# Reordering the opening of an eight-core channel-attention kernel, and moving two roundings of x from ScalarE to GpSimd

**Profiler page.** The page is one execution under the profiler, slowest core; times in us unless marked ns, Lnnn a source line. Parts: engine busy times, 40 slices in busy tenths (PEclk is TensorE's granted clock), DMA queues, the critical chain, the costliest instruction groups (busy, mean ns, idle before and its releaser), DMA issues.

```text
span 368.1 us, 8386 instructions; the slowest of 8 cores (366.5 to 368.1 us)
## 1 busy us (share of the span) xinstructions
PE 355.4 (97%) x2761; PEld 339.1 (92%) x2761; DVE 284.1 (77%) x567; ACT 240.1 (65%) x378; POOL 158.2 (43%) x141
## 2 busy tenths in 40 slices
PE   6799999999999999999999999999999999999991
PEld 5689899999999999999999999999999999999991
DVE  2876875687878888787888788788877978898655
ACT  4687956766758586666767666675867667475410
POOL 1244513645554434455543445555343455331442
PEclk9999999999999999999999999999999999999998
DMA  6300015146564734556273564636255452622112
GB/s 172 126 4 2 0 60 127 46 151 136 167 146 99 208 129 160 128 186 160 87 220 95 172 136 182 144 134 178 90 174 171 156 133 116 172 101 73 60 60 115
DMA packets 28556, 45.77 MB, mean 124 GB/s; under 512 B 3424, under 2 KB 20704, under 8 KB 28512
## 3 DMA queue, kind: packets, MB, share of 16 engines
q1 hardware_dynamic: 28368, 44.96, 42.0%
q10 hardware_dynamic: 144, 0.26, 0.2%
HBM read 26.07 MB, written 19.14 MB: 123 GB/s over the span
## 4 chain that ended last, share of the span: by engine, by line
PE 92%; DVE 3%; issue 1%; DMA 1%; ACT 1%; POOL 0%; POOLq 0%; DVEq 0%; SPq 0%; ACTq 0%
PE att_ps L896 60%; PE score_ps L851 16%; PE turn_ps L885 4%; PE turn_ps L887 4%; PE turn_ps L886 4%; DMA wq_sb<-wq_rep 1%; DVE neg_max L602 1%; PE turn_ps L869 1%; PE score_ps L836 1%; DVE y_sb L687 1%; PE turn_ps L870 1%; PE turn_ps L871 1%; DVE last_stats L702 0%; ACT probs L476 0%; PE turn_ps L826 0%
## 5 line engine op out<-in xcount | busy, mean ns | idle before, releaser
L896 PEld LDWEIGHTS att_ps<-values,probs 128*128 128x128 f32 x2048 | 248.1, 191 | 11.4 <-issue 0.8
L896 PE MATMUL att_ps<-values,probs 128*128 128x129 f32 x2048 | 250.1, 274 | 0.2 <-POOL values L358 0.2
L476 ACT ACTIVATE probs<-score_ps,neg_max 128x1024 f32<-128x1024 f32 x128 | 142.7, 1115 | 96.3 <-DVE neg_max L602 96.2
L602 DVE TENSOR_REDUCE neg_max<-score_ps 128x1 f32<-128x1024 f32 x128 | 155.8, 1217 | 30.0 <-PE score_ps L851 28.6
L851 PE MATMUL score_ps<-queries 96*128 96x512 f32 x256 | 86.7, 420 | 1.3 <-ACT probs L476 1.1
L365 POOL TENSOR_TENSOR y_sb<-y_sb,x_sb 128x1024 f32<-128x1024 f32 x15 | 35.4, 2363 | 83.9 <-ACT y_sb L486 83.1
L335 POOL TENSOR_TENSOR x_lo<-x_sb,x_hi 128x1024 fp32r<-128x1024 f32 x15 | 35.4, 2362 | 62.6 <-ACT x_hi L433 62.6
L342 POOL TENSOR_TENSOR vt<-vt,value_bias 128x512 f32<-128x512 f32 x32 | 40.8, 1274 | 19.6 <-ACT vt L445 19.6
L655 DVE SCALAR_TENSOR_TENSOR pre<-att_ps,col_inv,vt 128x128 f32<-128x128 f32 x128 | 37.7, 345 | 6.4 <-DVE col_inv L646 2.9
L851 PEld LDWEIGHTS score_ps<-queries 96*128 96x128 f32 x256 | 39.7, 190 | 2.6 <-issue 2.2
L358 POOL TENSOR_TENSOR values<-vt,values 128x256 f32<-128x256 f32 (+1 forms) x45 | 33.5, 758 | 8.6 <-DVE values L636 8.6
(11 more groups left out here) (82 smaller groups left out, 211.1 us busy)
## 6 DMA issues: line engine op xcount, KB each, us to landing
x_sb<-x SPq DMA_DIRECT2D x15, 512.0 KB, 4.0
out<-y_sb SPq DMA_DIRECT2D x15, 512.0 KB, 2.7
shuffle<-squares SPq DMA_DIRECT2D x14, 512.0 KB, 4.2
shuffled<-shuffle SPq DMA_DIRECT2D x56, 128.0 KB, 3.3
q_stage<-q_shuffle SPq DMA_DIRECT2D x39, 128.0 KB, 4.4
queries<-q_shuffle SPq DMA_DIRECT2D x39, 128.0 KB, 4.3
q_shuffle<-q_parts SPq DMA_DIRECT2D x13, 256.0 KB, 2.2
x_sb<-x SPq DMA_DIRECT2D x2, 256.0 KB, 3.7
```

What stands on the lines that cost most here:

```text
L476: act.activation(to, score, ACT.Exp, bias=neg_max[:, p, k:k + 1], accum_out=row_sum[:, p, k:k + 1]).then_inc(exp_done, 1)
L602: dve.tensor_reduce(neg_max[:, b % 2, k:k + 1], score_ps[:, k % 2, :], AX.X, ALU.max, negate=True).then_inc(max_done, 1)
L896: done = pe.matmul(att_ps[:, (b * NO + g) % 2, at:at + VW], probs[:, b % 2, i, j * P:(j + 1) * P], values[:, b % 2, i, :], start=(i == 0 a ...
```

**Timings so far.**

| | before |
|---|---|
| median of 3 runs | 372.48 us (369.29 to 372.73) |
| profiled execution, its own time | 369.68 us |
| its span on the slowest core | 368.1 us |
| TensorE busy | 355.4 us (97%) |
| VectorE busy | 284.1 us (77%) |
| ScalarE busy | 240.1 us (65%) |
| GpSimd busy | 158.2 us (43%) |
| TensorE on the chain that ended last | 92% |
| granted TensorE clock, mean of each core | 0.992 to 0.997 |

**Computes.**

```python
x_q = einsum('dc,bcn->bnd', wq, x)            # wq: 32 x 128
x_k = einsum('dc,bcn->bdn', wq, x)
attn = softmax(einsum('bnd,bdm->bnm', x_q, x_k), axis=-1)
attn = attn / (EPS + attn.sum(axis=1, keepdims=True))
x_v = einsum('dc,bcn->bdn', adj, x) + bv
x_r = einsum('bdn,bnm->bdm', x_v, attn)
t = batch_norm(einsum('dc,bcn->bdn', adj, x - x_r) + bt)   # stored statistics
y = x + relu(t)
out = layernorm(x + y, axis=-1)
```

**Modification.** The three constant transfers become one, issued on ScalarE's queue. The first half of the first map's values is computed ahead of all scores, into the second score buffer. The filler products before the first scores go from 7, 8 and 2 to 7 and 2 calls. Attention products of the first map, the third projection and the first `combine` move to earlier slots. The roundings of `x` for the third and fourth map (maps 2 and 3) go from ScalarE to GpSimd.

```diff
+        const_sb = sb("const_sb", [P, REP + C + NVEC])
+        wq_sb = const_sb[:, 0:REP]
+        adj_sb = const_sb[:, REP:REP + C]
+        vec = const_sb[:, REP + C:REP + C + NVEC]
...
+        def values_home(b, half):
+            return score_ps[:, 1, :] if (b, half) == (0, 0) else turn_ps[:, :]
...
-        WARM = (7, 8, 2)
+        WARM = (7, 2)
...
-            sp.dma_start(wq_sb[:, :], wq_rep).then_inc(wq_loaded, 16)
-            sp.dma_start(vec[:, :], vectors).then_inc(vec_loaded, 16)
-            sp.dma_start(adj_sb[:, :], adj).then_inc(adj_loaded, 16)
...
+            def round_x(b):                                  # GpSimd
+                pool.wait_ge(x_loaded[b % XSLOTS], 16 * (b // XSLOTS + 1))
+                pool.wait_ge(vt_done, copies_to(b - 2, NB))
+                pool.tensor_copy(x_hi[:, b % 2, :], x_sb[:, b % XSLOTS, :]).then_inc(x_hi_done, 2)
...
+            add_bias(0, 0)
             split_x(1)
-            add_bias(0, 0)
             for k in range(NB):
                 scale_first_values(k)
                 if k == 1:
                     add_bias(0, 1)
-                if k == 4:
-                    add_bias(1, 0)
-                if k == 6:
+                if k == 3:
+                    round_x(2)
+                if k == 5:
                     split_x(2)
-                if k == 7:
-                    add_bias(1, 1)
-                    split_x(3)
-                    scale_values(1, 0)
-                    scale_values(1, 1)
+            add_bias(1, 0)
+            round_x(3)
+            add_bias(1, 1)
+            split_x(3)
+            scale_values(1, 0)
+            scale_values(1, 1)
...
+            act.dma_start(const_sb[:, :], constants).then_inc(constants_loaded, 16)
             act.wait_ge(made_const, 2)
             act.activation(first_exp[:, :], minus_half[:, :], ACT.Exp)
+            act.wait_ge(constants_loaded, 16)
+            act.copy(wq_hi[:, :], wq_sb[:, :]).then_inc(wq_hi_done, 1)
             round_x(0, 0)
-            act.wait_ge(wq_loaded, 16)
-            act.copy(wq_hi[:, :], wq_sb[:, :]).then_inc(wq_hi_done, 1)
-            round_x(0, 1)
-            round_q(0)
             act.wait_ge(const_mm, 1)
             act.copy(w_hi[:, C:2 * C], att_ps[:, 0, 0:C]).then_inc(w_hi_done, 1)
-            round_x(1)
+            round_x(0, 1)
+            round_q(0, 0, 0)
             act.wait_ge(const_mm, 3)
             act.copy(w_hi[:, 0:C], att_ps[:, 1, 0:C]).then_inc(w_hi_done, 1)
             act.copy(value_bias[:, :], att_ps[:, 1, C:2 * C]).then_inc(w_hi_done, 1)
+            round_q(0, 0, 1)
+            round_q(0, 1, 0)
+            round_q(0, 1, 1)
+            copy_vt(0, 0)
+            round_x(1)
...
                 if t == 1:
-                    copy_vt(0, 0)
-                if t == 3:
                     copy_vt(0, 1)
                 if t == 4:
-                    round_q(1)
-                if t == 5:
-                    round_x(2)
+                    round_q(1, 0, 0)
+                    round_q(1, 0, 1)
                 if t == 7:
                     copy_vt(1, 0)
-                if t == 10:
+                if t == 9:
                     copy_vt(1, 1)
                 if t == 11:
-                    round_x(3)
-                if t == 12:
-                    round_q(2)
+                    round_q(2, 0, 0)
+                    round_q(2, 0, 1)
```

VectorE makes the scaled adjacency ahead of the first split of `x`, all four query splits of the first map ahead of the first row maximum, and `combine(0, 0)` ahead of row maximum 11, not behind 12. TensorE:

```diff
+                if k == 1 and b == 0:
+                    pe.wait_ge(vt_copied, 1)
...
             keep_warm(WARM[0])
-            project_first()
-            keep_warm(WARM[1])
             pe.wait_ge(made_const, 4)
             pe.transpose(att_ps[:, 0, 0:C], adj_scaled[:, :], ident[:, :]).then_inc(const_mm, 1)
-            keep_warm(WARM[2])
+            keep_warm(WARM[1])
+            project_first(0)
+            pe.wait_ge(neg_copied, 1)
+            pe.matmul(att_ps[:, 1, 0:C], adj_sb[:, :], adj_sT_neg[:, :], start=True, stop=True).then_inc(const_mm, 1)
+            pe.matmul(att_ps[:, 1, C:2 * C], bv_cols[:, :], adj_sT_neg[:, :], start=True,
+                      stop=True).then_inc(const_mm, 1)
+            project_first(1)
+            values_and_adj(0, 0)
             for t in range(START_SLOTS):
                 scores(t // NB, t % NB)
-                if t == 0:
-                    # the two products of adj_sT_neg stood here
                 if t == 1:
-                    values_and_adj(0, 0)
-                if t == 3:
                     values_and_adj(0, 1)
-                if t == 4:
+                if t == 2:
                     attend_first(0)
-                if t == 5:
+                if t == 3:
+                    attend_first(1)
+                if t == 4:
                     project(1)
+                if t == 5:
+                    attend_first(2)
                 if t == 6:
-                    attend_first(1)
-                    attend_first(2)
+                    attend_first(3)
+                    attend_first(4)
                 if t == 7:
-                    attend_first(3)
+                    attend_first(5)
                     values_and_adj(1, 0)
                 if t == 8:
-                    attend_first(4)
+                    attend_first(6)
                 if t == 9:
                     values_and_adj(1, 1)
                 if t == 10:
-                    attend_first(5)
+                    attend_first(7)
                 if t == 11:
-                    attend_first(6)
-                if t == 12:
-                    attend_first(7)
-                if t == 13:
                     project(2)
-                if t == 14:
+                if t == 12:
                     attend_first_rest(0)
                     attend_first_rest(1)
+                if t == 13:
                     attend_first_rest(2)
-                if t == 15:
                     attend_first_rest(3)
```

More of the change, by code:

```diff
@@ L44, with attention_kernel @@
 BV, BT, GAMMA, BETA, MEAN, VAR = range(6)
-def attention_kernel(nc, x, adj, wq_rep, vectors, shuffle, q_shuffle, out):
+NVEC = 6
+def attention_kernel(nc, x, constants, shuffle, q_shuffle, out):
     B, C, N = x.shape
-    REP = wq_rep.shape[1]
+    REP = constants.shape[1] - C - NVEC
     D = REP // 3
@@ L74, in sem @@
             return ctx.enter_context(nc.semaphore(name))
-        adj_sb = sb("adj_sb", [P, C])
-        wq_sb = sb("wq_sb", [P, REP])
-        vec = sb("vec", [P, 6])
+        const_sb = sb("const_sb", [P, REP + C + NVEC])
+        wq_sb = const_sb[:, 0:REP]
+        adj_sb = const_sb[:, REP:REP + C]
+        vec = const_sb[:, REP + C:REP + C + NVEC]
         zeros = sb("zeros", [P, P])
@@ L127, in attention_kernel @@
         turn_ps = ctx.enter_context(nc.psum_tensor("turn_ps", [P, 2 * BANK], F32))
-        wq_loaded = sem("wq_loaded")
-        vec_loaded = sem("vec_loaded")
-        adj_loaded = sem("adj_loaded")
+        constants_loaded = sem("constants_loaded")
         x_loaded = [sem(f"x_loaded{i}") for i in range(XSLOTS)]
@@ L433, in round_x, with round_q @@
                 act.copy(x_hi[:, b % 2, cols], x_sb[:, b % XSLOTS, cols]).then_inc(x_hi_done, inc)
-            def round_q(b):
+            def round_q(b, half, side):
                 cuts, inc = parts_of(b)
[L438 to L441, removed]
+                cols = cuts[half]
+                act.wait_ge(q_done, 2 * b + inc * (half + 1))
+                act.copy(queries[:, b % 2, side, cols], turn_ps[0:REP, cols]).then_inc(q_rounded, inc)
             def copy_vt(b, half):
@@ L445, in copy_vt @@
                 act.copy(vt[:, b, half * 4:half * 4 + 4, 0:2 * C],
-                         turn_ps[:, :].rearrange("p (n w) -> p n w", n=4)).then_inc(vt_copied, 1)
+                         values_home(b, half).rearrange("p (n w) -> p n w", n=4)).then_inc(vt_copied, 1)
             def copy_pair(b, i):
@@ L702, in last_statistics @@
                 dve.bn_stats(last_stats[:, g, :], y_sb[:, LAST % 2, group_columns(g)]).then_inc(last_stats_done, 1)
[L705 to L709, removed]
+            dve.wait_ge(constants_loaded, 16)
             dve.tensor_scalar(bn_veps[:, :], vec[:, VAR:VAR + 1], EPS_BN, None, ALU.add).then_inc(bn_chain, 1)
@@ L714, in _ @@
             dve.tensor_scalar(bv_cols[:, :], zeros[:, :], vec[:, BV:BV + 1], None, ALU.add).then_inc(bn_chain, 1)
-            split_q(0, 0, 0)
-            split_q(0, 1, 0)
+            dve.wait_ge(wq_hi_done, 1)
+            dve.tensor_tensor(wq_lo[:, :], wq_sb[:, :], wq_hi[:, :].bitcast(F32), ALU.subtract).then_inc(wq_lo_done, 1)
             dve.wait_ge(bn_chain, 4)
@@ L719, in _ @@
                                      ALU.mult, ALU.mult).then_inc(bn_chain, 1)
-            dve.wait_ge(adj_loaded, 16)
             dve.wait_ge(bn_chain, 5)
             dve.tensor_scalar(adj_scaled[:, :], adj_sb[:, :], bn_scale[:, 0:1], None, ALU.mult).then_inc(made_const, 1)
+            split_first_x(0)
+            adj_parts()
+            split_first_x(1)
+            product_low_part()
```

(83 more changed lines are left out.)

**Effect.** The edit cost 2.2% of the run time.

| | before | after |
|---|---|---|
| median, all runs | 370.61 us (5 runs, 369.29 to 372.73) | 379.05 us (5 runs, 378.22 to 400.80) |
| ratio, 95% interval, without the two runs over 400 us | | 1.022 (1.019 to 1.025) |
| profiled execution: its time, span of the slowest core | 369.68, 368.1 us | 379.05, 377.5 us |
| spans of the eight cores | 366.5 to 368.1 us | 373.6 to 377.5 us |
| TensorE busy | 355.4 us (97%) | 357.1 us (95%) |

The change made the kernel 2.2% slower, 8.4 us. By that measure the changed kernel takes 377.1 us (5 runs, 376.7 to 377.4).

What follows compares the result with a forecast made beforehand. TensorE was taken to bound the kernel; filler (2.49 us) and early holes (1.34 and 0.62 us) made a 4.4 us ceiling. Half, 2.2 us, off 372.5 us gave 370.3 us, range 367.4 to 372.9.

Steps and rivals of the forecast that it cites:

- TensorE bounds the opening, and only what is wasted before 20 us can be won: Opening: TensorE is short of work only early, 3.66 of 5.00 us busy from 15 to 20 us, full from 20 to 25.
- The first score tile comes within 0.5 us of where it was: Start of the opening: the tile still waits for constants, two projections and their splits, so it moves less than 0.5 us.
- The filler products that I counted as won: Before the first scores: 16 filler products, 2.49 us on the chain, counted in the 4.4 us ceiling.
- Half of a ceiling of 4.4 us is won over the slots: Opening: filler products 2.49 us plus holes of 1.34 and 0.62 us make the ceiling; half, 2.2 us, comes off.
- From there on TensorE is full, so the gain reaches the end: After the early opening: TensorE is full, so the 2.2 us gained carry through, 372.5 to 370.3 us.
- The two roundings go to GpSimd and count for little: Opening: ScalarE loses two roundings of 1.05 us each to GpSimd, which has room; ScalarE was idle beside them.
- The strongest way to slower: Opening: first value half delays second score tile and all slots by 1.5 us, nothing gained, 374 us; no separate chance given.

**Why the prediction was wrong.**

I forecast 370.3 us, 2.2 us below the 372.5 us then known for the kernel before (370.61 us over five runs), and gave "slower by over 1%" a chance of 0.04. The kernel got 2.2% slower, 379.05 us. In what follows, slot n is the work on TensorE behind score tile n in the opening; stretches are means over the eight cores where nothing else is said. **The main cause is that the change took TensorE's work out of the last start slots: TensorE stands empty for 4.1 us between score tiles 15 and 16, and then works 4 to 6 us at half clock.** From tile 15 to tile 18 it takes 15.0 us, before the change 9.7. With the attention products, the projections and the other engines' work of slots 2 to 15 put back where they were, and the new start kept, that stretch takes 9.7 us again and tile 18 comes 4.6 us earlier (56.98, not 61.59 us), of the 7.8 us by which the change delays it.

- *TensorE bounds the opening, and only what is wasted before 20 us can be won.* Right for the kernel before: its stretch from 20 us on is all but full, up to the end of the last slot (on the slowest core at 46.4 us; the 45.52 us that I named is where its last products begin). It was also the whole basis of the sum, and it does not carry over to another order. A full engine stays full only where its work stays beside the waits of the others.
- *The first score tile comes within 0.5 us of where it was.* The first step that failed. It starts 3.0 us later on average (14.1, not 11.1 us) and 4.6 us on the slowest core. Before, the first projection needed only the query weights and half a map. After, TensorE's first real product is the turn of the scaled adjacency: it waits for the constants, which landed 3.5 to 6.1 us after issue, and then 1.8 us for variance, power and scale on the other engines. From landing to tile 0 it is 7.5 to 8.6 us on each core, so the core with the last landing has the latest tile. With the loads of the later maps held back the constants land within 4.3 us everywhere, and tile 0 starts at 12.0 to 13.9 us, on average 1.7 us (slots put back) or 2.2 us (slots as changed) later than before, with the product of the adjacency and 12 value products now ahead of tile 0. The filler products that I counted as won were beside the chain of the constants and splits, and what replaced them is longer. Part of it also runs at half speed: TensorE stands idle for 1.6 to 4.2 us ahead of that first real product, and on the slowest core one product of the projection then takes 0.43 us from start to start, where at full clock it takes 0.23 us. What this adds to the late start was not separated.
- *Half of a ceiling of 4.4 us is won over the slots.* The slots from 0 to 15 give 0.5 us back. The early attention products were to fill holes, but they made one: on the slowest core the first waits until 21.15 us for GpSimd, which has to split the second map (2.37 us) before it can scale the values. Tile 3 then starts 6.2 to 6.7 us behind tile 0, before 5.6 to 5.7. Part of the forecast gain is real: with the moved slots put back, tile 3 follows tile 0 after 4.6 us, 1.05 us less than before. But with slots 2 and 3 then empty, TensorE waits 1.6 us ahead of tile 4, and six of eight cores lose 1.3 to 1.6 us there to the half clock. The two cores that keep the full clock take 31.9 us from tile 0 to tile 15, before the change 33.0.
- *From there on TensorE is full, so the gain reaches the end.* The decisive step that failed. I checked that it was full in the old order, and took no account of what stands beside which wait in the new one. In the new order, slots 14 and 15 are where VectorE splits the queries of the third map (2.47 us), combines (about 1.4 us) and takes two maxima, and where the fourth map's values cannot start, since they need those splits. The old order had 3.6 us of products there (32 at 0.11 us). The new one has none.
- *The two roundings go to GpSimd and count for little.* Right: 1.04 us there, and with the slots put back and the roundings still on GpSimd the slots take on average as long as before (33.1 us from tile 0 to tile 15, before 33.0).
- *The strongest way to slower: the first values push everything back by 1.5 us, 374 us.* Right in kind and too small, and it was the smaller of the two causes. With the slots put back and the new start kept, the kernel takes 372.15 us beside 368.7 us for the kernel before on the same chip, 3.5 us more, and tile 0 starts 3.1 us later.

Two late moves were also taken back one at a time, and neither alone brings the time back. With the last products alone put back into slots 14 and 15, the hole opens in slots 12 and 13 (1.25 and 2.20 us), the clock falls there, and 1.8 us are won. With row maximum 14 alone taken ahead of the splits, the hole falls from 4.1 to 3.0 us and 1.4 us are won. How much of the rest belongs to the third projection and its rounding, one or two slots earlier, and how much to the early attention products, was not separated.

The half clock is a part of this with a size of its own. In the changed kernel tile 17 follows tile 16 after 5.5 to 6.6 us, before after 4.05. With about 2.6 us of zero products in slot 14 the hole is 2.1 us; two of eight cores then keep the full clock and take 4.05 us, and six take 5.4 us. In the changed kernel's windows around the hole the granted clock is 0.50 or 1.00, and between them only where a window straddles a change. The Trainium skill, "TensorE: Matmul & The Clock Gate", section "What's actually happening", says that a gate passes half or all of a 2.4 GHz clock depending on how busy the array has lately been; these windows agree in both levels.

The spread between cores at the start, 3.5 to 6.1 us for one transfer of 115 KB, shrinks to 3.8 to 4.3 us when the map loads on the other issuing engine's queue are held back. The Trainium skill, "DMA: Bandwidth & Descriptors", section "Issuing engines are not separate DMA queues", says that transfers from different issuing engines run on the same 16 DMA engines and interleave; the two measurements agree with that.

**What to carry to other kernels.**

Work that fills a wait is not free to move: before taking it from a slot, list what the other engines do there and what the next dependent product waits for. A sum made from an engine's full stretches holds for the old order alone. When small constants are put into one transfer, the first product that needs any of them waits until all have landed; ask which constant the first real work needs, and what else is in flight when it is loaded.

**What the runs showed of the hardware.**

- In the profiled execution of the changed kernel the same transfer of 115 KB landed between 4.6 and 7.2 us by core, 3.5 to 6.1 us after its issue, and the slowest core was the one on which it landed last.
- A hole of 2.1 us on TensorE, with zero products filling the slot before the last tile ahead of it, was followed by the half clock on six cores and not on two. Holes of 1.25 and 2.20 us with little work between them were followed by it on all eight (tile 14 to tile 15 took 4.6 to 6.0 us, with full clock 3.4). A hole of 1.64 us behind two slots without products was followed by it on six of eight.
- The granted clock can read 1.00 before its first change while the products run at half speed: on core 0 of the changed kernel, at a reading of 1.00, a projection product took 0.43 us from start to start at 8 us and 0.23 us at 10 us. The durations of equal products are the surer reading there.
